# Second attention: row scores contracted over 65 partitions instead of 64

**Profile.** How to read it: one execution, slowest core, us unless ns; L and a number is a source line. 1 busy time by engine, 2 the same in 40 slices (tenths; PEclk the granted TensorE clock), 3 DMA queues, 4 the chain that set the end, 5 groups by cost and what they waited for, 6 DMA issues and landing times. The chain is left out here.

```text
span 276.2 us, 4131 instructions; the slowest of 8 cores (272.5 to 276.2 us)
## 1 busy us (share of the span) xinstructions
PE 226.9 (82%) x1556; PEld 158.4 (57%) x1556; DVE 183.6 (66%) x377; ACT 98.0 (35%) x161; POOL 40.1 (15%) x38
## 2 busy tenths in 40 slices
PE   8289999960005999999999769977999978799994
PEld 3269999940001656655666426443566765388883
DVE  1639999998976899999974666685335453233332
ACT  1046100221123453454644010644346691342230
POOL 1100000403001000000000041224237461100000
PEclk9759999997555999999999988998589995699999
DMA  4744850000922200000000000203300000000001
GB/s 103 220 129 138 211 162 21 0 0 0 88 64 102 92 0 4 0 0 2 0 1 2 0 5 1 87 19 98 58 0 3 3 3 0 1 2 0 2 0 38
DMA packets 17256, 11.46 MB, mean 42 GB/s; under 512 B 9554, under 2 KB 14802, under 8 KB 17234
## 3 DMA queue, kind: packets, MB, share of 16 engines
q1 hardware_dynamic: 16660, 10.88, 16.4%
q10 hardware_dynamic: 576, 0.32, 0.5%
HBM read 9.80 MB, written 1.38 MB: 40 GB/s over the span
## 5 line engine op out<-in xcount | busy, mean ns | idle before, releaser
L979 PE MATMUL banks<-row_memory,w_hi 128*128 128x256 f16 (+1 forms) x264 | 55.9, 321 | 0.2 <-ACT row_memory L932 0.2
L254 PE MATMUL banks<-w_hi 128*128 128x512 f16 x70 | 23.2, 482 | 29.2 <-PEq L882 25.1
L1005 PE MATMUL banks<-w_hi,arena 128*128 128x256 f16 x192 | 35.0, 273 | 0.1
L979 PEld LDWEIGHTS banks<-row_memory,w_hi 128*128 128x128 f16 x264 | 25.8, 98 | 14.0 <-ACT row_memory L932 0.9
L1056 DVE TENSOR_TENSOR arena<-arena 128x512 f16<-128x512 f32 x24 | 16.6, 690 | 23.4 <-ACT arena L946 23.1
L939 ACT ACTIVATE arena<-banks,c_ge 128x512 f32<-128x512 f32 x24 | 16.5, 688 | 43.1 <-PE banks L979 43.1
L979 PE MATMUL banks<-row_memory,w_lo 128*128 128x256 f16 (+1 forms) x132 | 31.6, 321 | 0.0
L254 PEld LDWEIGHTS banks<-w_hi 128*128 128x128 f16 x70 | 8.0, 120 | 40.2 <-issue 35.6
L647 PE MATMUL banks<-arena,con 128*128 128x128 f32 x208 | 25.0, 275 | 0.0
L1528 DVE TENSOR_REDUCE nmax<-banks 128x1 f32<-128x512 f32 (+1 forms) x32 | 16.3, 553 | 12.3 <-PE banks L1388 12.3
L647 PEld LDWEIGHTS banks<-arena,con 128*128 128x128 f32 x208 | 24.0, 192 | 0.0
(11 more groups left out here) (166 smaller groups left out, 362.7 us busy)
## 6 DMA issues: line engine op xcount, KB each, us to landing
arena<-in_b_qkv_t SPq DMA_DIRECT2D x1, 1280.0 KB, 6.8
arena<-in_gate_scale_t SPq DMA_DIRECT2D x4, 256.0 KB
arena<-in_up_scale_t SPq DMA_DIRECT2D x4, 256.0 KB
arena<-in_down_scale_t SPq DMA_DIRECT2D x4, 256.0 KB
con<-in_consts SPq DMA_DIRECT2D x1, 529.0 KB, 17.0
row_memory<-in_x SPq DMA_DIRECT2D x4, 128.0 KB, 6.0
row_memory<-in_x_rows SPq DMA_DIRECT2D x1, 512.0 KB, 14.6
scratch<-arena SPq DMA_DIRECT2D x4, 128.0 KB, 4.8
```

The lines of the kernel that those rows point to most:

```text
L254: nc.tensor.matmul(o, w_hi[0][:, F - P:F], w_hi[0][:, F - ROWS:F], start=True, stop=True)
L979: ins = nc.tensor.matmul(o[:, g * rows:(g + 1) * rows][:, cols], w[:, c:c + P], xx[:, kt, cols], start=n == 0, stop=n == 3 * KT - 1)
L1005: ins = nc.tensor.matmul(down_tile(j), v[i % R][:, g * rows + j * P:g * rows + (j + 1) * P], w[:, c:c + D], start=False, stop=end and v is ...
```

**Starting point.**

| what | before |
|---|---|
| time, median of 3 runs (range) | 278.66 us (277.49 to 284.8) |
| profiled execution, its own time | 277.93 us |
| profiled execution, span of the slowest core (core 5) | 276.2 us |
| spans of the 8 cores | 272.5 to 276.2 us |
| mean granted TensorE clock, core 5 | 0.895 |
| busy: TensorE matmul / weight load / VectorE / ScalarE / GpSimd | 82% / 57% / 66% / 35% / 15% |
| matmuls of the row scores, 16 of 64x512 and 16 of 64x256 | 6.6 us and 4.7 us busy |
| mask matmuls behind them, 32 of 128x256 | 9.5 us busy |

**Computes.**

```python
q = q * cos + _rotate_half(q) * sin
k = k * cos + _rotate_half(k) * sin
scores = jnp.einsum('bhqd,bhkd->bhqk', q, k) / norm
scores = jnp.where(causal, scores, mask_value)
attn = jax.nn.softmax(scores, axis=-1)
out = jnp.einsum('bhqk,bhkd->bhqd', attn, v)
```

**Change tried.**

`qs` and `ks` get a 67th partition. Partition 64 is now a row in which `ks` holds the constant and `qs` holds zero; the two halves of the maximum move to partitions 65 and 66. Row scores contract partitions 0 to 64, and the added one contributes zero. Column scores contract 0 to 66. The constant rows come in by two DMAs (three rows of `ks`, one of `qs`), and TensorE waits for them ahead of the first row scores instead of ahead of the first column scores.

```diff
-        qs = part([66, NH, OWN], f16)
-        ks = part([66, NH, ROWS], f16)
+        qs = part([67, NH, OWN], f16)
+        ks = part([67, NH, ROWS], f16)
...
-                    sp.dma_start(ks[64:66], ring_rows).then_inc(s["b_max_row_in"], 16)
+                    sp.dma_start(ks[64:67], ring_rows[0:3]).then_inc(s["b_max_row_in"], 16)
+                    sp.dma_start(qs[64:65], ring_rows[3:4, :, 0:OWN]).then_inc(s["b_max_row_in"], 16)
...
-                            sp.dma_start(qs[64 + lo:65 + lo, 2 * q:2 * q + 2, :].rearrange(
+                            sp.dma_start(qs[65 + lo:66 + lo, 2 * q:2 * q + 2, :].rearrange(
                                 "o n (t r) -> o (n t) r", r=P), mxh[:, q % 2, lo, :]).then_inc(max_in, 16)
...
-                            nc.tensor.matmul(S[:, o:o + w], qs[0:64, n, t * P:(t + 1) * P], ks[0:64, n, 0:w],
+                            nc.tensor.matmul(S[:, o:o + w], qs[0:65, n, t * P:(t + 1) * P], ks[0:65, n, 0:w],
                                              start=True, stop=False, skip_group_check=True)
...
-                            nc.tensor.matmul(S[:, o:o + w], ks[0:66, n, t * P:(t + 1) * P],
-                                             qs[0:66, n, t * MKQ:OWN], start=True, stop=False,
+                            nc.tensor.matmul(S[:, o:o + w], ks[0:67, n, t * P:(t + 1) * P],
+                                             qs[0:67, n, t * MKQ:OWN], start=True, stop=False,
                                              skip_group_check=True)
...
+                    pe.wait_ge(s["b_max_row_in"], 32)
                     row_scores(0)
                     row_scores(1)
...
-                    pe.wait_ge(s["b_max_row_in"], 16)
                     column_scores(0)
...
-    arrays["ring_rows"] = np.full((2, NH, ROWS), 2.0 ** MAX_EXP, np.float16)
+    arrays["ring_rows"] = np.full((4, NH, ROWS), 2.0 ** MAX_EXP, np.float16)
+    arrays["ring_rows"][3] = 0
```

**Estimate beforehand.** It took TensorE to bound the second attention's loop. Savings of 3.5 us (heads 6 to 15) and 0.4 us (heads 0 to 5), less 0.3 us for new waits, made about 3.6 us: 278.66 to 275.0 us, range 271.0 to 278.2.

**After the run.** Faster: a run takes 1.4% less time than it did.

The changed kernel was timed against the kernel before on two occasions. The ratio of times was 0.9856 (95% interval 0.9792 to 0.9920) in the first and 0.9903 (0.9871 to 0.9936) in the second, where the kernel before took 277.57 us (median) and the changed one 275.01 us. The change saves 1.0 to 1.4%.

What follows compares the result with a forecast made beforehand.

Steps and rivals of the forecast that it cites:

- The cause: Second attention's row scores: each change between 64 and 128 partitions loses about 0.10 us; 65 partitions should make it vanish.
- TensorE sets the pace in the loop: Second attention's loop: TensorE is busy the whole 16.80 us between 201.7 and 218.5 us, at full clock.
- 0.7 us for a pair of heads: Loop of the second attention: four changes in an even head, three in an odd one, save 0.7 us per pair.
- 0.3 us in all for new short waits: Second attention: new short waits for the maxima may give back 0.3 us of the saving.
- 0.4 us from heads 0 to 5: Heads 0 to 5 save only 0.4 us, because TensorE then waits for ScalarE and for VectorE's maxima.
- 3.5 us for the five pairs: Heads 6 to 15, five pairs run while TensorE is never idle, save 3.5 us.
- The clock: Loop: waits for maxima could drop the granted clock to half, as near 191 us; counted only as a risk.
- The feared other side: Loop at half clock: 8 us of work doubles, about 283 us; slower by over 2% was given 0.04.

**Why the prediction was right, and where its terms were off.**

It forecast 1.3% (275.0 us from 278.66) by cheaper handovers in the loop. The measured ratio was 0.9856 (0.9792 to 0.9920) on one occasion and 0.9903 (0.9871 to 0.9936) on another, the second 275.01 us against 277.57: the right direction and mechanism, with three of the terms off. That 275.0 and 275.01 agree is luck, since the kernel before took 277.57 us there and not 278.66.

**The cause: right.** TensorE lost about 0.10 us each time the contraction changed between 64 and more partitions, and with 65 it no longer does: the mask starts 0.22 us after a 512-column row score instead of 0.32, the next strip 0.12 us after a 256-column mask instead of 0.22. Two runs show it. With everything of the change kept and only the row scores put back to 64 partitions, the kernel took 277.23 us, a ratio of 1.0002 (0.9977 to 1.0026) to the kernel before: the whole effect hangs on the 65th partition. With the old kernel's row scores left at 64 and only the mask brought down to 64 partitions, the handovers inside the row scores fell in the same way and the ratio was 0.9878 (0.9848 to 0.9908): not 64 partitions are dear, but changing to and from them. The traces show where the time goes: the mask's weight load, which with 65 partitions starts together with the row score ahead of it (both at 206.98 us on core 0), came with 64 only as the mask itself started (both at 206.82 us on core 0 before). The load takes 0.10 us, as much as the handover lost. This fits the Trainium skill, page "TensorEngine Tiling (Array Packing)", section "Key Properties": "Changing tiling mode (not just tile) drains the TensorE". That a contraction over 64 partitions counts as another mode than one over more is a reading of these runs, and no run shows it directly.

**TensorE sets the pace in the loop: right.** It was busy for all of 16.80 us before and for 13.88 of 13.90 us after.

**0.7 us for a pair of heads: the handovers were right, the new wait was too small.** The pair of heads 8 and 9 fell from 4.74 to 4.03 us, by the whole 0.7; the next two pairs fell to 4.20 us, by 0.54. The prediction gave 0.3 us in all for new short waits, but 0.17 us came back in each pair from heads 10 and 11 on, about 0.5 us in all: an even head's second strip may not be written until VectorE has read the transposed maxima out of the same bank, and this wait, hidden before, now lies open (0.28 us instead of 0.11). With the maxima moved to another bank the 0.28 fell to 0.11 and the pair to 4.11 us.

**0.4 us from heads 0 to 5: too much, it was nothing.** From the first row score to the last wait ahead of the loop core 0 took 15.21 us before and 15.22 after. Four waits, two for VectorE's maxima, one for ScalarE's exponential and one for a DMA, grew by 1.89 us together and took it all. TensorE does not set the pace there. With 3.5 us for the five pairs, 0.5 given back and nothing from heads 0 to 5, the sum is about 3.0 us, an estimate, where the prediction had 3.6.

**The clock: missed.** It was thought of only as a risk, and the sum took all five pairs at full clock, though heads 6 and 7 ran at the lower one. In fact it moved both ways, and by the traces it is why the slowest core gained less than the others. On core 0 the stretches at the lower clock (1.2 GHz) shrank, from about 9.8 to 6.8 us near the loop's start and from 6.7 to 3.4 us at the passage to the feed-forward block. On core 2 the first was 10.3 us and a further one of 6.7 us appeared near the loop's end. Heads 6 and 7, at the loop's start, show it best, with the same cheaper handovers on both cores: 9.15 us on core 0 before, 7.26 on core 0 of the changed kernel, 8.59 on core 2. Counted from the first row score to the end of the span, core 0 went from 100.5 to 94.7 us, core 2 of the changed kernel took 97.6. The slowest core sets the time: over the seven executions of the changed kernel that were compared, the median core took 269.2 us on the first occasion and 269.45 on the second, against 274.2 for the kernel before on the second, which is 1.7 to 1.8% less, but the slowest core was each time one with a mean clock under 0.90, and took 272.6 and 272.9 us against 275.6, which is 1.0 to 1.1% less. Before, eleven of twelve slowest cores had 0.907. So the slowest core gained 2.7 to 3.0 us, near the 3.0 that the handovers give, and the median core about 2 us more. That the shorter row scores moved the clock is seen beside them in the traces, but no run separated it: one that fills the 1.91 us wait ahead of the loop was not tried.

The feared other side, 8 us of loop work at the lower clock and 283 us, did not come; 6.7 us on two of the eight cores did.

**What to carry to other kernels.**

Where matmuls over 64 partitions alternate with matmuls over more, look at the distances between starts, not at busy time: here the busy time of the row scores hardly moved while each handover fell by 0.10 us. Bringing both kinds to the same side removed the loss between them here, by a zero row on the one (65 partitions, ratio 0.9856 and 0.9903) or by 64 partitions in the other too (ratio 0.9878, with half of the mask left out). Fewer than 64 partitions were not measured. A saving on the engine that sets the pace is worth what the next wait leaves of it, stage by stage: here most of it in the loop, and none of it in the part ahead of the loop.

**What the runs showed of the hardware that was not expected.**

- The cost of a change was about the same in microseconds at either clock. At the lower one, a 512-column row score over 64 partitions handed over after 0.54 us (190.98 to 191.52 on core 0 before) and one over 65 after 0.41 us (191.49 to 191.90 on core 0 after): 0.13 us, against 0.10 at the higher one. From a 256-column mask to the next strip it was 0.33 us before (191.52 to 191.85) and 0.21 after (191.90 to 192.11).
- One dear handover is left: from the 256-column mask with 128 weight columns to the values' matmul with 64 it takes 0.20 us (207.59 to 207.79), and from the mask to column scores, which have 128, 0.11 us. Whether the width of the weights is the reason was not tested.
- With the same program and in the same execution, core 0 of the changed kernel spent 6.8 and 3.4 us at the lower clock from 190 us on, and core 2 10.3, 6.7 and 3.4 us; they ended at 270.0 and 273.5 us.
